# The expert stage of an eight-layer kernel: ranks by a bitwise search and one-hot lists instead of counting

## The diff under test

The counting is taken out. Gates are transposed to one row per expert and tile, and step "probe" compares them with three trial values at once, 15 rounds of two bits each; TensorE sums the counts of an expert and "settle" keeps the largest trial that at least 256 gates reach. "mark" and "place" turn the threshold into a position (1 to 256) of each chosen row. For each expert, 16 one-hot compares ("hot") feed 16 products of five columns (three parts of the gate, and two of the row's number), which list its rows; "pick" gathers these rows from a copy of the normalised rows in DRAM, which the stage before now stores ("store rows"). "order" ranks the 256 gates among themselves, and the codes (rank and expert) are scattered into a table of 2048 x 8 numbers ("send codes"), two experts later and behind the next gathers. The table is read once ("codes"), and "choose" finds each row's expert, address and gate for all tiles together. The key products of layer 1 stand between the rounds of normalisation, the value products of layer 3 between the probes, and the key parts of layer 3 and the values of layer 1 behind the lists. Expert results are copied by ScalarE instead of VectorE.

```diff
@@ class L0Attention
+        self.xn = nc.dram_tensor("normed_rows", [N, D], F32, kind="Internal").ap()
 def project_steps(self, u):
-            out += self.norms.steps(1, u % 4) + [(self, "gate", (u % 4,))]
+            out += self.norms.steps(1, u % 4) + [(self, "store rows", (u % 4,)), (self, "gate", (u % 4,))]
@@ class L0Experts
 def order(self, mask, other):
-        out += divide[:-1] + keys[0:3] + divide[-1:] + project[0:4] + keys[3:4] + project[4:] + sink + keys[4:]
-        out.append((self, "begin", ()))
-        todo = []
-        for t in range(NT):
-            slots = spread(todo, 8)
-            if t:
-                out.append((self, "copy", (t,)))
-            for x in range(8):
-                out.append((self, "count", (t, x)))
-                out += slots[x] + last.get((t, x), [])
-            todo = self.weigh_steps(t)
-        return [s for s in out + todo + [(self, "send", (t,)) for t in (NT - 2, NT - 1)] + self.expert_steps(mask) if s]
+        out += divide[:-1] + keys[0:6] + divide[-1:] + project[0:4] + keys[6:8] + project[4:]
+        later = keys[8:]
+        for i in range(8):
+            out += [(self, "sum", (i,)), later[i], (self, "sink", (i,))]
+        out.append((self, "spread", ()))
+        values, splits = other.value_steps(), [(self, "split", (i,)) for i in range(4)]
+        for i in range(15):
+            out.append((self, "probe", (i,)))
+            out += splits[i - 1:i] if i else []
+            out += values[i:i + 1] + [(self, "settle", (i,))]
+        out += [(self, "mark", ()), (self, "place", ())] + mask.load_steps(0, 2) + [(self.keys, "ones", ())]
+        for x in range(11):
+            slots = {}
+            put = lambda t, *steps: slots.setdefault(t, []).extend(steps)
+            if 1 <= x < 9:
+                put(3, (self, "list", (x - 1,)))
+                put(5, (self, "cast", (x - 1,)))
+                put(9, (self, "pick", (x - 1,)))
+                put(15, (self, "order", (x - 1,)))
+            if 0 <= x - 3 < 8:
+                put(10, (self, "send codes", (x - 3,)))
+            if 0 <= x - 2 < 8:
+                put(13, (self, "flip", (x - 2,)))
+            if 0 <= x - 3 < 8:
+                put(2, (self, "expert", (x - 3,)), (self, "put", (x - 3,)))
+            for t in range(NT):
+                if x < 8:
+                    out.append((self, "hot", (x, t)))
+                out += slots.get(t, [])
+        parts = other.part_steps()
+        out += mask.turn_steps(0, 2) + mask.load_steps(2, 4) + [(self, "codes", ())] + parts[0:4]
+        dense = weave((parts[4:], 0.0, 1.0), (self.keys.value_steps(), 0.05, 1.0))
+        out += [(self, "choose", ())] + [(self, "get", (t,)) for t in range(NT)] + dense[:13] + mask.turn_steps(2, 4)
+        adds = []
         for g in range(4):
-            out += [(self, "add", (t,)) for t in range(4 * g, 4 * g + 4)]
+            adds += [(self, "add", (t,)) for t in range(4 * g, 4 * g + 4)]
             if g < 3:
-                out += self.norms.steps(2, g)
-        return out
+                adds += self.norms.steps(2, g)
+        out += weave((adds, 0.0, 1.0), (dense[13:], 0.05, 0.5))
+        return [s for s in out if s]
 def gpsimd(self, e, at, step, key):
+        elif step == "pick":
+            at.wait_ge(k.dv_misc, ("who", x))
+            for h in range(2):
+                e.indirect_dma_start(self.xe[:, x, h, :], None, self.att.xn[:, :],
+                                     bass.IndirectOffsetOnAxis(self.who[:, x, h:h + 1], 0)).then_inc(
+                    *self.ld_xe[x].up(h, 16))
+        elif step == "send codes":
+            at.wait_ge(k.dv_misc, ("code", x))
+            for h in range(2):
+                e.indirect_dma_start(self.cd[:, :], bass.IndirectOffsetOnAxis(self.cell[:, x, h:h + 1], 0),
+                                     self.code[:, x, h:h + 1], None).then_inc(*self.st_code.up(x, 16))
 def tensor(self, e, at, step, key):
+        elif step == "probe":
+            e.matmul(PS[:, 2, 0:3], self.same_expert, self.cnt[:], start=True, stop=True).then_inc(
+                *k.pe_misc.up(("probe", i)))
+        elif step == "hot":
+            e.matmul(PS[0:5, x % 2, 0:256], self.part[:, x, t, :], self.oh[:, (16 * x + t) % 24, :],
+                     start=t == 0, stop=t == NT - 1).then_inc(*k.pe_up.up(("E", *key)))
 def vector(self, e, at, step, key):
+        elif step == "probe":
+            for j in range(3):
+                m = e.tensor_scalar(self.junk[:, j, :], self.GT[:], trial[:, j:j + 1], 0.0, ALU.is_ge, ALU.add,
+                                    accum_out=self.cnt[:, j:j + 1])
+        elif step == "settle":
+            e.scalar_tensor_tensor(out=held[:, 0:3], in0=PS[:, 2, 0:3], scalar=255.5, in1=trial, op0=ALU.is_ge,
+                                   op1=ALU.mult).then_inc(*k.dv_misc.up(("held", i)))
+            e.tensor_reduce(best, held, AX.X, ALU.max).then_inc(*k.dv_misc.up(("settled", i)))
+                e.tensor_tensor(self.trial[:, (i + 1) % 2, :], best.bitcast(I32).to_broadcast([128, 3]),
+                                self.bits[:, 3 * i + 3:3 * i + 6], ALU.bitwise_or).then_inc(
+                    *k.dv_misc.up(("trial", i + 1)))
+        elif step == "hot":
+            if n >= 24:
+                at.wait_ge(k.pe_up, ("E", (n - 24) // 16, (n - 24) % 16))
+            e.tensor_scalar(self.oh[:, n % 24, :], self.places, self.pos[:, x, t:t + 1], None, ALU.is_equal).then_inc(
+                *k.dv_misc.up(("hot", *key)))
...
```

More of the change, by code:

```diff
@@ L10 @@
 I32 = mybir.dt.int32
+U16 = mybir.dt.uint16
 ALU = mybir.AluOpType
@@ L333, in vector @@
                 at.wait_ge(k.pl_root, (layer, g))
+            if (layer, g) in self.stored:
+                at.wait_ge(*self.stored[layer, g])
             if (layer, g) != (0, 0):
@@ L452, in __init__ @@
         self.ld_rec = k.new("ld_rec")
+        self.xn = nc.dram_tensor("normed_rows", [N, D], F32, kind="Internal").ap()
+        self.st_xn = k.new("st_xn")
+        for g in range(3):
+            norms.stored[1, g + 1] = (self.st_xn, g)
+        norms.stored[2, 0] = (self.st_xn, 3)
         norms.use(self.ring, 0, 0, 4)
@@ L532, in sync @@
             e.dma_start(self.bo[:], a["L0_xattn_bo"].to_broadcast([128, D])).then_inc(*k.ld_w.up("bo", 16))
[L533 to L535 removed]
+            e.dma_start(self.gw[:], halves(a["L0_ffn_gate_w"])).then_inc(*k.ld_e0.up("gw", 16))
+            e.dma_start(self.c16[:], a["c_images"]).then_inc(*k.ld_e0.up("consts", 16))
             for x in range(8):
@@ L538, in sync @@
                     *k.ld_e0.up("all", 16))
+        elif step == "store rows":
+            g, = key
+            at.wait_ge(k.dv_xg, (1, g, 3))
+            e.dma_start(self.xn[512 * g:512 * g + 512, :].rearrange("(i p) n -> p i n", p=128), k.xg[:]).then_inc(
+                *self.st_xn.up(g, 16))
         elif step == "recip" and key[0] < 15:
@@ L895, in __init__ @@
         self.k, self.norms, self.att, self.keys = k, norms, att, keys
[L896 to L909, removed]
+        alias = lambda name, at, shape, dt=F32: k.nc.alloc_sbuf_tensor_at(name, shape, dt, offset=at)
+        base = keys.end
+        self.xT = alias("xeT", base + 12864, [128, 4, 512])
+        self.T_at = base + 21056
+        self.oh = alias("oh", base + 28160, [128, 24, 256], BF16)
+        self.xe = alias("xe", base + 41024, [128, 8, 2, D])
+        self.yg = alias("yg", base + 41024, [128, NT, D])
+        self.ye = alias("ye", base + 57408, [128, 8, 2, D])
+        self.wk_at = base + 73792
+        scope = Region(k.nc, base + 75872, k.TOP - 18880)
+        self.bits = scope.place("bits", [128, 46], I32)
+        self.first = scope.place("first", [128, 8, NT], F32)
+        self.parts = scope.place("parts", [128, 640], U16)
         self.zero = scope.place("zero", [128, D], F32)
@@ new lines, in __init__ @@
+        self.cnt = scope.place("cnt", [128, 3], BF16)
+        self.junk = scope.place("junk", [128, 3, 128], BF16)
+        self.seen = scope.place("seen", [128, 5, 256], BF16)
+        self.markT = scope.place("markT", [128, 2, 128], BF16)
+        self.mark = scope.place("mark", [128, 2, 128], BF16)
+        self.rowcnt = scope.place("rowcnt", [128, 2], BF16)
+        self.pos_g = scope.place("pos_g", [128, 128], F32)
+        self.pos_e = scope.place("pos_e", [128, 128], F32)
+        self.in_e = scope.place("in_e", [128, 128], F32)
@@ new lines, in __init__ @@
+        self.pos = scope.place("pos", [128, 8, NT], F32)
+        self.slot = scope.place("slot", [128, 8, NT], F32)
+        self.Gm = scope.place("Gm", [128, 8, NT], F32)
+        self.rows = scope.place("rows", [5, 2, 256], BF16)
+        self.val = scope.place("val", [128, 2, 2], F32)
+        self.who = scope.place("who", [128, 8, 2], I32)
+        self.cell = scope.place("cell", [128, 8, 2], I32)
+        self.tally = scope.place("tally", [128, 2, 2, 3], F32)
+        self.rank = scope.place("rank", [128, 2, 2], F32)
@@ L927, in __init__ @@
```

(210 more changed lines are left out.)

289 lines of the change are left out of this document (155 added, 134 removed).

## The computation

```python
def _L0_ffn_ref(x, gate_w, experts):
    ...
    gate_logits = jnp.einsum('bnd,de->bne', x, gate_w)
    competitive_gates = sinkhorn(gate_logits)              # 8 rounds: columns, then rows, to sum 1
    vals, idx = jax.lax.top_k(jnp.swapaxes(competitive_gates, -1, -2), M)   # M = 2048 / 8 = 256
    ...
    routed = x[b_idx, routed_indices]
    routed = jnp.transpose(routed, (2, 0, 1, 3))
    outputs = jnp.einsum('ebmd,edf->ebmf', routed, experts)
    outputs = outputs * jnp.transpose(gate_values, (2, 0, 1))[..., None]
    vals_bmed = jnp.transpose(outputs, (1, 2, 0, 3))
    routed_back = jnp.zeros_like(x).at[b_idx, routed_indices].set(vals_bmed)
    return routed_back

x = x + _L0_xattn_ref(_layernorm(x, axis=-1), ctx_1024, ...)
x = x + _L0_ffn_ref(_layernorm(x, axis=-1), L0_ffn_gate_w, L0_ffn_experts)
x = x + _L1_xattn_ref(_layernorm(x, axis=-1), ctx_1024, mask_BxSxS2_ik0, ...)
...
```

## Baseline

| | us |
|---|---|
| median of 3 runs | 2463.33 (2458.9 to 2464.45) |
| the profiled execution | 2469.11, span 2467.3 |
| busy: TensorE | 2243.6 (91%) |
| busy: VectorE | 1746.3 (71%) |
| busy: ScalarE | 1244.0 (50%) |
| busy: GpSimd | 194.1 (8%) |

### Its profile

The page is one execution under the profiler, slowest core; times in us unless marked ns, Lnnn a source line. Parts: engine busy times, 40 slices in busy tenths (PEclk is TensorE's granted clock), DMA queues, the critical chain, the costliest instruction groups (busy, mean ns, idle before and its releaser), DMA issues. The chain is left out here.

```text
span 2467.3 us, 36156 instructions
## 1 busy us (share of the span) xinstructions
PE 2243.6 (91%) x13842; PEld 1186.3 (48%) x13842; DVE 1746.3 (71%) x3634; ACT 1244.0 (50%) x1702; POOL 194.1 (8%) x233
## 2 busy tenths in 40 slices
PE   8999999999657868999988999878999999999888
PEld 3232323223322355778666877654344444443487
DVE  4787878885579844342654666868799999997385
ACT  3555555554258721112533333421688777876753
POOL 1000000000035520000000000001000000000011
PEclk9899999998778878999988999885899999998889
DMA  4000000000131142210001111022301111010232
GB/s 136 1 10 9 10 8 8 10 10 5 52 140 42 70 158 78 94 36 1 13 6 58 67 68 56 5 45 72 73 9 21 28 18 31 2 36 2 73 132 71
DMA packets 63557, 108.65 MB, mean 44 GB/s; under 512 B 13417, under 2 KB 45173, under 8 KB 62357
## 3 DMA queue, kind: packets, MB, share of 16 engines
q1 hardware_dynamic: 61428, 101.61, 13.2%
q0 software_dynamic: 1536, 4.20, 0.5%
q10 hardware_dynamic: 418, 0.50, 0.1%
HBM read 88.01 MB, written 17.73 MB: 43 GB/s over the span
## 5 line engine op out<-in xcount | busy, mean ns | idle before, releaser
L2909 DVE TENSOR_REDUCE pm<-PS 128x1 f32<-128x512 f32 x768 | 473.7, 684 | 45.4 <-PE PS L2748 44.2
L2870 ACT ACTIVATE P<-PS 128x1024 f32<-128x1024 f32 (+1 forms) x416 | 422.5, 1024 | 125.6 <-PE PS L2786 123.1
L2748 PE MATMUL PS<-Ks,Qs 49*128 49x512 f32 x768 | 304.6, 484 | 18.7 <-DMA Qs<-q_parts 12.5
L2786 PE MATMUL PS<-Qs,Ks 51*128 51x512 f32 (+1 forms) x832 | 311.5, 460 | 0.4 <-ACT P L2870 0.4
L745 ACT ACTIVATE P<-PS 128x1024 f32<-128x1024 f32 (+1 forms) x208 | 213.5, 1026 | 172.0 <-PE PS L655 120.8
L2806 PE MATMUL PS<-P,V 128*17 128x256 f32 (+2 forms) x3072 | 262.5, 415 | 1.4
L669 PE MATMUL PS<-P,V 128*64 128x512 f32 (+1 forms) x832 | 227.6, 626 | 0.0
L834 DVE TENSOR_TENSOR acc<-acc,P 128x1024 f32<-128x1024 f32 (+1 forms) x176 | 214.5, 1219 | 2.8 <-DVE acc L834 0.5
L2786 PEld LDWEIGHTS PS<-Qs,Ks 51*128 51x128 f32 (+1 forms) x832 | 128.2, 186 | 172.7 <-issue 141.3
L393 POOL TENSOR_TENSOR rstd<-rstd,half 128x4 f32<-128x4 f32 x25 | 28.5, 1141 | 1857.6 <-DVE rstd L325 1857.6
L2748 PEld LDWEIGHTS PS<-Ks,Qs 49*128 49x128 f32 x768 | 128.2, 196 | 52.7 <-DVE pm L2909 29.0
(11 more groups left out here) (374 smaller groups left out, 4687.7 us busy)
## 6 DMA issues: line engine op xcount, KB each, us to landing
mi<-in_mask SPq DMA_DIRECT2D x32, 800.5 KB, 4.3
We<-in_L_ffn_w SPq DMA_DIRECT2D x16, 1024.0 KB, 6.7
Wg<-gate_rows SPq DMA_DIRECT2D x8, 1024.0 KB, 13.0
Qs<-q_parts SPq DMA_DIRECT2D x90, 64.0 KB, 2.8
R<-denominators SPq DMA_DIRECT2D x30, 128.0 KB, 2.9
Ks<-k_parts SPq DMA_DIRECT2D x18, 200.1 KB, 5.9
q_parts<-T SPq DMA_DIRECT2D x6, 512.0 KB, 2.8
k_parts<-Tk SPq DMA_DIRECT2D x6, 400.0 KB, 2.7
```

What stands on the lines that cost most here:

```text
L2748: m = e.matmul(PS[:, b, :], self.Qs[rows, s, pr, q0:q0 + 128], self.Ks[rows, s, pr, cs], start=True, stop=not masked)
L2786: m = e.matmul(ps, self.Ks[rows, s, pr, ks], self.Qs[rows, s, pr, q], start=True, stop=not masked)
L2870: e.activation(self.P[0:r, n % 4, :, :], PS[0:r, b:b + 2, :], ACT.Exp, scale=0.25).then_inc(*k.ac_exp.up((3, n)))
L2909: e.tensor_reduce(self.pm[:, u % 2, i, c:c + 1], PS[:, ring.of(("max", key)), :], AX.X, ALU.max).then_inc(*k.dv_max.up((3, *key)))
```

## On the chip

Faster: a run takes 3.3% less time than it did.

| | before | after |
|---|---|---|
| median, us | 2461.11 (2453.62 to 2464.45, 4 runs) | 2379.18 (2375.07 to 2384.38, 4 runs) |
| ratio after / before | | 0.9672, 95% interval 0.964 to 0.9705 |
| span of the profiled execution, us | 2467.3 | 2382.6 |
| VectorE busy, us | 1746.3 | 1661.5 |
| ScalarE busy, us | 1244.0 | 1125.7 |

A forecast was written before the change was run, and what follows sets the result against it. VectorE and ScalarE were taken to pace the 175.8 us counting loop. Terms 21 + 43 + 7 + 64 + 20 + 30 + 5 gave 190 us instead of 271, about 81 us less: 2382 us, range 2352 to 2415.

The forecast's parts named there:

- The overlap of the lists with the expert products: After the counting loop: the change was to partly overlap the 42.8 us tail that stood behind the loop.
- the normalisation: Between last gate logits and first compare: 21 us of normalisation was to be kept.
- Lists, "about 8 us of VectorE an expert": Listing each expert's rows: sixteen compares of 0.3 us, five tallies and short copies, 64 us for eight experts.
- Search, "2.9 us a round": Threshold search: 15 serial rounds, 2.4 us each alone, 2.9 us with value steps in thirteen, 43 us together.
- Key products moving into the normalisation's waits: Key products standing behind the normalisation were to move into its waits, each 0.69 us of VectorE.
- Marks, "some 7 us": Between search and lists: marks and positions of the chosen rows were to take some 7 us.
- The way from the lists to the final gathers: After the last list: its gather, product, store and the reading of codes, 20 us.
- the stretch behind it: Final gathers, additions and first norm, 30 us as before, plus 5 us for products formerly hidden in the loop.
- The way to the other side, one chain of waits with rounds of some 19 us: Lists: in-order engines chain list, gather and transposition, 19 us a round instead of 8, kernel near 2470 us; slower 0.04.

## Looking back

### Why the prediction was right, and where its steps were not

The main cause is the counting work itself. Before, every expert's gates were compared with the gates of all rows, tile by tile, and VectorE and ScalarE were busy for 151.4 and 134.1 of 175.8 us of that loop. After, a search over bits, a few marks and one-hot lists of 256 columns need 112.4 us for the same choice. The forecast gave the loop to those two engines, and that was right in the main, VectorE being the fuller one: with layer 3's products and their copies taken out of the old loop it still took 164.6 of 177.4 us, VectorE worked 152.9 us of it, and the kernel grew to 2501.4 us because the products then stood alone. The overlap of the lists with the expert products, which the forecast named beside it, is not the source: with all expert products put behind the lists, the changed kernel took 2367.9 us, less than the change's 2379.2. Of the stage's 78.7 us, 65.0 come from counting against search, marks and lists (177.4 - 112.4), 14.8 from the shorter way to the final gathers and 2.7 from the normalisation, and 3.7 are lost behind the gathers.

The time came out within 3 us of the forecast, and that closeness is in part luck: the normalisation and the search took 9.3 us more than their terms, the other four terms 7.2 us less, so the errors cancel. Besides, 6 us of the difference between the two profiled executions lie outside the stage, where the forecast had none.

- **Lists, "about 8 us of VectorE an expert": wrong.** The total was close (64 forecast, 62.4 measured), its reason was not. VectorE has 5.35 us of work an expert: a one-hot compare costs 0.20 us (26 in 5.18 us), not 0.3. The rest, 18.6 us, was waiting. Each expert's product and its copy stood ahead of the next list's copy and cast, so a full round with a product took 7.6 to 9.6 us. The shorter rounds had a product of 1.99 us, at a granted clock of 1.00, the longer ones one of 3.35 to 3.61 us, at 0.53 to 0.58. With the product moved nine compares later, the lists fell to 45.4 us and the kernel to 2362.4 us. The Trainium skill, page PSUM — Partial Sum Buffer, section Engine vs sequencer instructions, says that ScalarE's and VectorE's queues are strictly first in, first out and that matrix products start and complete in program order; the trace agrees: ScalarE began the list's copy at 778.00 us, right behind the product's copy at 777.51.
- **Search, "2.9 us a round": mis-sized, 3.34 us.** The chain of compares, sum and choice takes 1.76 us, less than the 2.4 us estimated; the value step takes 2.16 + 1.27 us of TensorE, whose records overlap a little, more than the 2.3 us taken from a mean at mixed clock. With two of that step's three matrix products left out the search fell from 46.5 to 26.1 us and the kernel to 2359.4 us, so the step, not the chain, sets the round.
- **Key products moving into the normalisation's waits: only in part.** The wait is 0.69 us and a key product takes 3.0 us. One stood in every second round, delayed the next sum, and two rounds took 6.5 us instead of some 5.2; 21 us became 25.9. Still, of the 8.5 us that stood behind the normalisation 0.9 are left.
- **Marks, "some 7 us": 3.5 us measured. The way from the lists to the final gathers: 19.7 us against 20; the stretch behind it: 33.2 us against 30 + 5.** The last two hold.
- **The way to the other side, one chain of waits with rounds of some 19 us: it came true in small.** It cost 2.2 to 3.9 us a round, through the order of product and cast and not through the gathers.

The codes (rank and expert of each listed row) are scattered two experts late, and this made no measured difference: scattered at once, the kernel took 2381.7 us. The final gathers then started 3.3 us sooner, mostly because the lists were shorter in that execution, and the stretch behind took 3.0 us longer.

### What to carry to other kernels

A selection over many rows is priced by the engine that touches every element: replacing 128 wide compares by a 15-round search and lists saved 65 us here, although products that used to hide in the loop had to find new gaps. Work put into the gaps of a serial chain is free only while the step is shorter than the wait: here products of 2.16 + 1.27 us stood in a round that takes 1.76 us without the longer part. Where steps of two experts share in-order engines, put the step that others wait for first; moving each expert's product behind the next list's cast was worth some 15 us.

### What the runs showed of the hardware

TensorE can be busy without a break and keep its lower clock. In the search, and in the old kernel with the value products moved behind the loop, the granted clock was 0.50 (1.2 GHz) while TensorE worked 43.39 of 43.40 us and 42.90 of 43.00 us. In the second case the clock was 0.91 in the 16.6 us just ahead, where key products left TensorE idle for 3.6 us. First a stretch of the changed kernel's search; then, from the kernel before, a stretch of its counting loop and a value step in it:

```profile
692.40:735.80 43.40, 43.39 (x92) 21.56 (x92) 18.82 (x121) 5.73 (x15) 0.00 (x0) 0.50 0.12 39
...
822.00:850.00 28.00, 24.09 (x84) 9.90 (x82) 23.51 (x72) 21.19 (x52) 16.71 (x29) 0.89 0.13 46
...
830.76 1.18 PE L2370 MATMUL PS<-wv,big 128*128 128x272 f32 x4
831.87 0.72 PE L2372 MATMUL PS<-bv,onesf 1*128 1x272 f32 x2
```

The same value steps took 2.16 + 1.27 us in the search. Inside the old counting loop nine of the 13 took 1.18 or 1.19 + 0.72 us; there, from 822 to 850 us, the mean granted clock was 0.89 and TensorE was busy for 24.1 of 28.0 us. The Trainium skill, page TensorE: Matmul & The Clock Gate, section What's actually happening, says that "the default state is throttled, and activity releases the throttle". These stretches differ: work without a gap did not release it, and here the measurement decides. What in the neighbouring work of the old loop raised the clock was not isolated.
